# Seven buffers of exponentials, one steady place for split Q and K pieces, the router's bias on VectorE, and two jobs placed elsewhere

## What was changed

Six edits, made together. The ring P has seven buffers instead of six. A split Q or K piece lies in one place (`split`), each waiting for the store of the piece before it; the 16 pieces of the first sequence alternate between it and `turned`, the memory that later holds `yT` and `hmT`. The bias of the router's logits is added by VectorE into the second eight columns of the bank, instead of by a one-row matmul on TensorE. `load_ab` is issued at half 1 of the second slot of a sequence instead of half 24 of the first. The denominators are taken at half 11 or 3 instead of 10 or 6. ScalarE's `softmax_sum` stands ahead of the copies of its half, and VectorE's copy of the denominators behind its other work.

```diff
--- before.py
+++ after.py
@@ -29,7 +29,7 @@
     LAST = SLOTS - 1
     MAXES = 4 * KB
     KS = 3 * HD + 2
-    NP, NMX = 6, 3
+    NP, NMX = 7, 3
     LEAD = 4
     MAX_AT = 26
     EPS, SCALING = 1e-5, 1.0 / R
@@ -177,7 +177,8 @@
 
     def den_at(s):
 
-        return 10 if not tail(s - 1) and (second(s) != second(s - 1) or s % PAIRS == 2) else 6
+
+        return 11 if not tail(s - 1) and (second(s) != second(s - 1) or s % PAIRS == 2) else 3
 
 
     def blocks(s, k):
@@ -235,6 +236,14 @@
                     for m in range(group[1]):
                         NORM[kind, KB * batch + group[0] + m] = len(NORMS) - 1
 
+
+    LOGITS = {}
+    for half, done in ENDS.items():
+        s, h = divmod(half + 1, HALVES)
+        for kind, n in done:
+            if kind == "lg":
+                LOGITS.setdefault(half + (1 if s and h == den_at(s) else 2), []).append(n)
+
     def ends(half, kind):
         return [n for k, n in ENDS.get(half, ()) if k == kind]
 
@@ -265,20 +274,21 @@
         a_s, b_s = wide_f[:, 0, :, :], wide_f[:, 1, :, :]
         wr_s, br_s = sb("wr_s", [128, KT, E]), sb("br_s", [128, E])
         xT_f, xT_s = twins("xT_s", [128, 2, KT, S])
-        split = sb("split", [128, 2, 2, 512], f32r)
+        split = sb("split", [128, 2, 512], f32r)
         stack0, stack1 = sb("stack0", [128, 3, 2, S], f32r), sb("stack1", [128, 2, 2, S], f32r)
         V, P, Psum = sb("V", [128, KB, D]), sb("P", [128, NP, S]), sb("Psum", [128, 2, S])
         attT, attT_s = twins("attT", [128, KT, S])
         pv_s, den_s, spread_s = sb("pv_s", [128, 2, 512]), sb("den_s", [128, 512]), sb("spread_s", [128, 16])
         r, r_s = twins("r", [128, KB, D])
-        yT, hm, hmT = sb("yT", [128, D]), sb("hm", [128, E * R]), sb("hmT", [128, E * R])
+        (turned_f, turned), hm = twins("turned", [128, 2, D]), sb("hm", [128, E * R])
+        yT, hmT = turned_f[:, 0, :], turned_f[:, 1, :]
         mxc, mm = sb("mxc", [128, 2, MAXES]), sb("mm", [128, 2, KB])
         mrow = sb("mrow", [2 * KB, 2, 128], f32r)
         ident, ones, rank = sb("ident", [128, 128]), sb("ones", [128, 32]), sb("rank", [128, E])
         mhalf, mone, eps_s, settle = sb("mhalf", [128, 2]), sb("mone", [128, 2]), sb("eps_s", [128, 2]), sb("settle", [128, 1])
         stats, mv = sb("stats", [128, KB, 6]), sb("mv", [128, KB, 2])
         ve, nmean, rstd, nmr = sb("ve", [128, 2]), sb("nmean", [128, 2]), sb("rstd", [128, KB]), sb("nmr", [128, KB])
-        lmax, nlmax, one_row = sb("lmax", [128, 1]), sb("nlmax", [128, 1]), sb("one_row", [1, 128])
+        lmax, nlmax = sb("lmax", [128, 1]), sb("nlmax", [128, 1])
         lexp, lsum, lrec = sb("lexp", [128, E]), sb("lsum", [128, 2]), sb("lrec", [128, 4])
         eq, eqm = sb("eq", [128, E]), sb("eqm", [128, 1])
 
@@ -306,7 +316,7 @@
         part_ready, part_added, o_ready, o_added = sem("part_ready"), sem("part_added"), sem("o_ready"), sem("o_added")
         stats_done, mv_done, dev_step, nmr_done = sem("stats_done"), sem("mv_done"), sem("dev_step"), sem("nmr_done")
         y_done, t1_ready, yT_done = sem("y_done"), sem("t1_ready"), sem("yT_done")
-        lg_ready, eq_done, h_ready = sem("lg_ready"), sem("eq_done"), sem("h_ready")
+        lg_ready, bias_done, eq_done, h_ready = sem("lg_ready"), sem("bias_done"), sem("eq_done"), sem("h_ready")
         lmax_done, lexp_done, eqm_done, lrec_done, hm_done = (sem(n) for n in ("lmax_done", "lexp_done", "eqm_done", "lrec_done", "hm_done"))
         t2_ready, hmT_done, z_ready, z_added = sem("t2_ready"), sem("hmT_done"), sem("z_ready"), sem("z_added")
         out_done, out_stored = sem("out_done"), sem("out_stored")
@@ -352,6 +362,10 @@
                 return [wqk_s[:, j, n, :, :] for n in range(2)]
             return [att_parts[:, 512 * j:512 * j + 512].rearrange("p (k n) -> p k n", n=128), raw_slice(j, r_s)]
 
+        def parts(n):
+
+            return turned if n < 16 and n % 2 else split
+
         def res(b):
             return x_tail if b + 1 == B else r[:, :, :]
 
@@ -368,7 +382,7 @@
                 return (add_done, last_added)[k % 2], (ADDS_BEFORE[p] if k % 2 == 0 else 0) + max(k // 2, 1)
             return add_done, ADDS_BEFORE[p] + (k if k < 2 else k - 2) + 1
 
-        CONSTS = 4 + 4 + E
+        CONSTS = 4 + 3 + E
 
         block = ctx.enter_context(nc.Block())
 
@@ -438,7 +452,7 @@
                 hi = (Q_HI, K_HI)[kind]
                 sp.wait_ge(lo_done, n + 1)
                 sp.dma_start(qk_d[b, hi:hi + 2, 128 * g:128 * g + 128, 512 * c:512 * c + 512].rearrange("l d t -> d l t"),
-                             split[:, n % 2, :, :].bitcast(f32)).then_inc(qk_stored[n % 2], 16)
+                             parts(n)[:, :, :].bitcast(f32)).then_inc(qk_stored[n % 2], 16)
 
             def load_parts(q, i, at, signal):
                 b, h = q // PAIRS, 2 * (q % PAIRS) + i
@@ -530,7 +544,7 @@
                     load_x(*LOAD_X[half])
                 if h == 2 and p == 1 and b + 1 == B:
                     load_res(b)
-                if h == 24 and p == 0 and b:
+                if h == 1 and p == 1 and b:
                     load_ab(b)
                 if h == 2 and p == 7 and 0 < b < B - 1:
                     load_wv(b + 1)
@@ -726,8 +740,8 @@
                 if n == 0:
                     pe.wait_ge(tail_loaded, 32)
                 for kt in range(KT):
-                    pe.matmul(bank[:, 0:E], yT[:, 128 * kt:128 * kt + 128], wr_s[:, kt, :], start=(kt == 0), stop=False)
-                pe.matmul(bank[:, 0:E], one_row[:, :], br_s[0:1, :], start=False, stop=True).then_inc(lg_ready, 1)
+                    done = pe.matmul(bank[:, 0:E], yT[:, 128 * kt:128 * kt + 128], wr_s[:, kt, :], start=(kt == 0), stop=(kt == KT - 1))
+                done.then_inc(lg_ready, 1)
 
             def h(n, kt, bank):
                 if kt == 0:
@@ -895,9 +909,12 @@
 
             def hi_part(n):
                 act.wait_ge(qk_ready, n + 1)
-                if n > 1:
-                    act.wait_ge(qk_stored[n % 2], 16 * (n // 2))
-                act.activation(split[:, n % 2, 0, :], BANK["qk", n][:, :], ACT.Copy).then_inc(hi_done, 1)
+                before = n - (2 if n < 16 else 1)
+                if before == 15:
+                    act.wait_ge(qk_stored[0], 16 * 8)
+                if before >= 0:
+                    act.wait_ge(qk_stored[before % 2], 16 * (before // 2 + 1))
+                act.activation(parts(n)[:, 0, :], BANK["qk", n][:, :], ACT.Copy).then_inc(hi_done, 1)
 
             def copy_v(n):
                 act.wait_ge(v_ready, n + 1)
@@ -933,7 +950,7 @@
                 act.wait_ge(eq_done, n + 1)
                 if n > 1:
                     act.wait_ge(lrec_done, n - 1)
-                act.activation(lexp[:, :], bank[:, 0:E], ACT.Exp, bias=nlmax[:, :], accum_out=lsum[:, n % 2:n % 2 + 1]).then_inc(lexp_done, 1)
+                act.activation(lexp[:, :], bank[:, E:2 * E], ACT.Exp, bias=nlmax[:, :], accum_out=lsum[:, n % 2:n % 2 + 1]).then_inc(lexp_done, 1)
 
             def layer_norm(kind, n):
                 b, t = divmod(n, KB)
@@ -973,6 +990,8 @@
                 exp(unit, c)
                 if half % HALVES == MAX_AT and s < LAST:
                     copy_max(s + 1)
+                for n in LOGITS.get(half, ()):
+                    softmax_sum(n, BANK["lg", n])
                 if c == 1 and k == 1 and s:
                     copy_out(s - 1)
                 for kind, n in ENDS.get(half, ()):
@@ -986,8 +1005,6 @@
                         copy_hmT(n, BANK[kind, n])
                 if half in X_HIGH:
                     x_high(*X_HIGH[half])
-                for n in ends(half - 2, "lg"):
-                    softmax_sum(n, BANK["lg", n])
                 for kind, late in (("o", 7), ("z", 11)):
                     for m in range(2):
                         for n in ends(half - late + m, kind):
@@ -1062,7 +1079,7 @@
 
             def lo_part(n):
                 dve.wait_ge(hi_done, n + 1)
-                dve.tensor_tensor(split[:, n % 2, 1, :], BANK["qk", n][:, :], split[:, n % 2, 0, :].bitcast(f32),
+                dve.tensor_tensor(parts(n)[:, 1, :], BANK["qk", n][:, :], parts(n)[:, 0, :].bitcast(f32),
                                   ALU.subtract).then_inc(lo_done, 1)
 
             def reciprocal(s):
@@ -1134,14 +1151,18 @@
             def largest_logit(n, bank):
 
                 dve.wait_ge(lg_ready, n + 1)
+                if n == 0:
+                    dve.wait_ge(tail_loaded, 32)
+                dve.tensor_tensor(bank[:, E:2 * E], bank[:, 0:E], br_s[:, :], ALU.add).then_inc(bias_done, 1)
+                dve.wait_ge(bias_done, n + 1)
                 if n:
                     dve.wait_ge(lexp_done, n)
-                dve.tensor_reduce(nlmax[:, :], bank[:, 0:E], AX.X, ALU.max, negate=True).then_inc(lmax_done, 1)
-                dve.tensor_reduce(lmax[:, :], bank[:, 0:E], AX.X, ALU.max).then_inc(lmax_done, 1)
```

(9 more changed lines are left out.)

## What the kernel has to compute

```python
xq, xk, xv = x @ wq.T, x @ wk.T, x @ wv.T               # reshaped to (4, 1024, 16, 32)
probs = softmax(einsum('bqhd,bkhd->bhqk', xq, xk))      # no scale, full float32
x = layernorm(x + einsum('bhqk,bkhd->bqhd', probs, xv) @ wo.T)
logits = x @ Wr.T + br                                  # 4096 tokens x 8 experts
h = einsum('nd,erd->ner', x, A)
y = einsum('ner,eor->neo', h, B) / 64
sel = y[argmax(softmax(logits))] * max(softmax(logits)) # one expert for each token
out = layernorm(x + sel)
```

## The kernel as it stood

| what | value |
|---|---|
| median of the runs | 1546.88 us |
| the profiled execution | 1550.41 us, its span 1548.6 us |
| TensorE matmuls (PE) | 1497.6 us busy, 97% |
| GpSimd (POOL) | 1159.3 us, 75% |
| VectorE (DVE) | 928.6 us, 60% |
| ScalarE (ACT) | 776.4 us, 50% |
| chain that ended last | PE 89%, DVE 4%, issue 2%, DMA 2% |
| PE's longest waits | scores for the DMA of `mrow`: 10.5 us in 2 waits, the longest 10.0; the first projection for `xT_s`: 10.3 us, once; scores for exponentials: 2.8 us in 4 waits |
| SyncE at `load_ab`, waiting for V projections | 38.7 us in 3 waits, the longest 23.1 |
| GpSimd's sums waiting for `den` | 112.5 us in 16 waits |
| ScalarE's exponentials waiting for GpSimd's sums (L581) | 20.4 us in 14 waits |
| stores of split pieces, issue to landing | 3.5 us, median |

### One profiled run, no edit

One profiled execution on the slowest core, in us unless ns is written; L12 is line 12 of the kernel. 1 busy time (PEld: TensorE's weight loads), 2 busy tenths in 40 slices (PEclk: granted clock), 3 DMA queues, 4 the chain that ended last, 5 costly groups with the idle time before them and its releaser, 6 DMA issues.

```text
span 1548.6 us, 20627 instructions
## 1 busy us (share of the span) xinstructions
PE 1497.6 (97%) x6936; PEld 869.7 (56%) x6936; DVE 928.6 (60%) x1691; ACT 776.4 (50%) x1421; POOL 1159.3 (75%) x654
## 2 busy tenths in 40 slices
PE   6999999999799999999999999999999999999998
PEld 5755556666455656556655655555655555554354
DVE  6756667665365655655566555566556666554633
ACT  3455656555354454545546445545555555445232
POOL 0367879999598777877889987778988898879401
PEclk9999999999899999999999999999999999999999
DMA  7354635554321322327342323315523222211001
GB/s 223 104 141 151 202 88 142 148 159 141 103 71 48 96 84 76 116 70 232 96 129 64 90 69 103 103 55 163 159 83 103 49 49 63 50 34 36 7 14 41
DMA packets 80217, 153.15 MB, mean 99 GB/s; under 512 B 19040, under 2 KB 26224, under 8 KB 79728
## 3 DMA queue, kind: packets, MB, share of 16 engines
q1 hardware_dynamic: 78720, 150.24, 33.6%
q0 software_dynamic: 336, 1.07, 0.2%
q10 hardware_dynamic: 1056, 0.52, 0.1%
HBM read 102.52 MB, written 48.49 MB: 98 GB/s over the span
## 4 chain that ended last, share of the span: by engine, by line
PE 89%; DVE 4%; issue 2%; DMA 2%; ACT 1%; POOL 1%; SPq 0%; POOLq 0%; ACTq 0%
PE w L670 16%; PE sc L801 15%; PE pv L813 15%; PE mx L791 15%; PE w L749 6%; PE w L736 6%; PE w L705 6%; PE mx L764 2%; DVE mxc L1020 2%; PE mx L729 1%; PE w L713 1%; PE mx L749 1%; DMA xT_s_f<-xT 1%; PE mx L721 1%; DMA stack<-mrow 1%
## 5 line engine op out<-in xcount | busy, mean ns | idle before, releaser
L1020 DVE TENSOR_REDUCE mxc<-mx 128x1 f32<-128x512 f32 x1024 | 685.0, 686 | 495.7 <-PE mx L791 493.3
L894 ACT ACTIVATE P<-sc 128x512 f32<-128x512 f32 x1024 | 598.7, 597 | 559.4 <-PE sc L801 528.1
L581 POOL TENSOR_TENSOR Psum<-Psum,P 128x1024 f32<-128x1024 f32 x296 | 695.9, 2380 | 30.0 <-ACT P L894 27.6
L801 PE MATMUL sc<-stack 98*128 98x512 f32 x1024 | 542.7, 532 | 13.6 <-DMA stack<-mrow 10.5
L791 PE MATMUL mx<-stack 96*128 96x512 f32 x1024 | 407.2, 403 | 5.2 <-ACT lexp L936 1.9
L801 PEld LDWEIGHTS sc<-stack 98*128 98x128 f32 x1024 | 194.6, 190 | 149.7 <-issue 82.7
L791 PEld LDWEIGHTS mx<-stack 96*128 96x128 f32 x1024 | 196.1, 192 | 119.3 <-issue 68.0
L813 PE MATMUL pv<-P,V 128*32 128x512 f32 x2048 | 250.3, 607 | 0.0
L578 POOL TENSOR_TENSOR Psum<-P 128x1024 f32<-128x1024 f32 x50 | 118.3, 2382 | 142.0 <-PE mx L764 112.5
L670 PE MATMUL w<-xT_s,wqk_s 128*128 128x512 f32 x624 | 198.1, 408 | 10.3 <-DVE xT_s L1037 10.3
L670 PEld LDWEIGHTS w<-xT_s,wqk_s 128*128 128x128 f32 x624 | 115.9, 191 | 73.0 <-issue 49.3
(11 more groups left out here) (149 smaller groups left out, 1074.5 us busy)
## 6 DMA issues: line engine op xcount, KB each, us to landing
stack<-qk_parts SPq DMA_DIRECT2D x186, 256.0 KB, 4.3
qk_parts<-split SPq DMA_DIRECT2D x64, 512.0 KB, 3.5
wqk_s<-wqk_parts SPq DMA_DIRECT2D x24, 512.0 KB, 4.6
xT_s_f<-xT SPq DMA_DIRECT2D x8, 1024.0 KB, 5.9
den_s<-den_parts SPq DMA_DIRECT2D x124, 64.0 KB, 2.1
r_f<-x SPq DMA_DIRECT2D x3, 2048.0 KB, 10.5
out<-r_f SPq DMA_DIRECT2D x12, 512.0 KB, 3.3
wide<-wv_parts SPq DMA_DIRECT2D x2, 2048.0 KB, 9.6
```

What stands on the lines that cost most here:

```text
L581: pool.tensor_tensor(sums(s)[:, i, :], sums(s)[:, i, :], P[:, unit % NP, :], ALU.add).then_inc(add_done, 1)
L801: pe.matmul(sc[c][:, :], stack(s, i)[0:KS, 0, 128 * kb:128 * kb + 128], stack(s, i)[0:KS, 1, 512 * c:512 * c + 512], start=True, stop=True ...
L894: act.activation(P[:, unit % NP, 512 * c:512 * c + 512], sc[c][:, :], ACT.Exp).then_inc(exp_done, 1)
L1020: dve.tensor_reduce(mxc[:, q % 2, at:at + 1], BANK["max", g][:, :], AX.X, ALU.max).then_inc(mx_done, 1)
```

## Measured

The kernel needs nearly the same time, 0.41% less.

The changed kernel takes 1541.63 us (median of 20 runs, 1535.39 to 1545.99), the kernel before 1547.8 us (20 runs). The ratio is 0.9959, 95% interval 0.9951 to 0.9968: 6.3 us faster, where 19 were forecast.

A forecast was written before the change was run, and what follows sets the result against it. TensorE, busy for 97% of the span, was taken to bound the kernel. The terms summed as 10 + 3 + 8 + 1 - 3 = 19 us faster, so 1528 us, with a range of 1519 to 1539 us.

The forecast's parts named there:

- The moved load: At the seam between two slots: moving the experts' weights' load behind the maxima removes TensorE's 9.97 us wait, 10.0 us gained.
- 3.2 us of slow clock: After that seam's stall: TensorE's granted clock of 0.71 instead of 1.00 for 11 us, 3.2 us more gained.
- The bias matmuls: In each tile's logits: they hold TensorE 0.32 us, 10 us over 32 tiles, 8 counted because of the closing stretch.
- The earlier denominators: Half 3 for 6: GpSimd begins sooner, TensorE loses nothing as GpSimd idles some 6 us ahead; 1 us with the seventh buffer.
- The store's wait: A piece waits for the store before it, 3.5 us of landing, pieces some 5 us apart: 3 us of TensorE waits lost.
- the 1 us: Earlier denominators and seventh buffer mainly end ScalarE waits that TensorE hardly felt, 2.8 us in all: 1 us gained.

## Review

### Why the prediction was wrong

A slot is the work on one pair of heads (32 slots, eight for each sequence), and a half one of its 32 steps.

The forecast was 19 us faster (1528 us, 1519 to 1539), from a removed stall of 13 us, 8 us of bias matmuls, 1 us from earlier denominators and the seventh buffer, and 3 us lost to a piece's wait for the store before it. The direction was right, the size three times too large: 6.3 us, ratio 0.9959 (0.9951 to 0.9968).

**The main cause.** The change takes the denominators of most slots three halves earlier, at half 3 of the next slot instead of 6, and in slot 7 GpSimd's sum isn't finished by then. TensorE stands 6.98 us where it had stood 1.55, with half the clock for 6.8 us from 4.4 us after the stall's start. Done alone to the kernel before, in this one slot, the earlier place costs 5.7 us (ratio 1.0037, 1.0022 to 1.0052). With it came a second loss that had been foreseen but set too low: the one place for split pieces costs 5.1 us alone (ratio 1.0033, 1.0018 to 1.0047). The two gains were real, 11.3 us from the moved load and 7.4 us from the moved bias when each was done alone, added up 18.7 (no run has just these two); 18.7 less 5.7 and 5.1 is 7.9, near the 6.3 measured. In the changed kernel with the denominators of slots 6 and 7 at half 6 again and two places for the second sequence's pieces, the rest of the change gives 15.5 us (ratio 0.9900, 0.9879 to 0.9921).

**The moved load: right.** The forecast took 10.0 us of stall and 3.2 us of slow clock, as the load of the experts' weights stood in SyncE's list ahead of the maxima. Moved alone, it gave 11.3 us (ratio 0.9927, 0.9909 to 0.9945), and the clock stayed full around the end of slot 8, where the stall had been. The 3.2 us were read a little high: the window of 11 us holds 0.9 us of the stall itself, and the lower level lasted 5.4 us after it, worth an estimated 2.7.

**The bias matmuls: right.** 0.32 us a tile, 8 us counted; alone 7.4 us (ratio 0.9952, 0.9934 to 0.9969). 2 of 10 us had been left out for the closing stretch, where TensorE waits for a chain that got one more step of VectorE (0.17 us a tile). The trace agrees with leaving them out: from the start of slot 31 it shows no gain (134.98 us against 134.44), in single executions with 9.8 and 2.9 us at the lower clock.

**The earlier denominators: the step that failed.** The prediction said that they "cost TensorE nothing, as GpSimd sits idle for some 6 us ahead of them". That is so in later slots: in slot 12 of the kernel before, GpSimd's sum ended 4.1 us into the slot, and its next one started at 11.3 us, after the denominators. (In the changed kernel it started at 10.6 us, waiting for exponentials instead: little sooner.) But it was taken for all slots. The row on that wait, 112.5 us in 16 waits, counts only the slots in which GpSimd waited at all, with one of 20.1 us among them; in slots 5 and 6 it didn't wait, and in slot 7 only 1.4 us.

Slots 4 to 6 last 36.5, 35.7 and 35.7 us in the kernel before, and in each GpSimd has 14 sums of 2.38 us and 2.65 us of normalising, 36.0 us: as much work as the slot is long. In slot 4 it also stood idle for 5.9 us, waiting for exponentials. From then on it stays some 9 us late: its last sum ends 8.9, 8.9 and 9.0 us into slots 5, 6 and 7. In slots 5 and 6 the denominators come at half 10 (11 in the changed kernel), 10.7 us in, after that end, so nothing shows there. Slot 7 is the first behind these that takes them earlier: half 6 comes some 7.5 us into it, half 3 only 3 us. In the kernel before slot 7 began at 321.73 us, and GpSimd's timeline shows its work for slot 6 without a gap, up to 330.69:

```profile
299.65 11.79 POOL L581 TENSOR_TENSOR Psum<-Psum,P 128x1024 f32<-128x1024 f32 x5
311.52 2.65 POOL L613 TENSOR_TENSOR attT_f<-pv_s,den_s 64x512 f32<-64x512 f32 x2
314.24 16.45 POOL L581 TENSOR_TENSOR Psum<-Psum,P 128x1024 f32<-128x1024 f32 x7
```

TensorE's wait for that very sum was in its list of waits:

```profile
PE mx L764 <- POOL Psum L581: 1.6, 1, 1.6
```

A wait of 1.6 us for the last event of a busy engine is no small number where the instruction that waits is about to be placed earlier; it says that all of the shift will be waited for. The page "Perfetto Trace Analysis" of the Trainium skill (Optimization Strategy) says that the most-contended engine can change between the regimes of a kernel. The trace agrees in part: in the changed kernel GpSimd was busy for 35.15 of slot 6's 35.38 us, against 75% over its span, but TensorE was busy for all 35.38 us there; which of them holds the other up shows in the wait in slot 7.

**GpSimd's lag is paid once, at the first dependence that asks for it.** This is why mending one stall gave so little. The stalls in slot 7 let GpSimd catch up. In the changed kernel, which stalls at half 3 of slot 7, the sum of slot 7 ended 3.9 us into slot 8, and TensorE hardly waited for it (0.21 us). With slot 6's denominators at half 6 again, slot 7's wait behind the store of a split piece grew instead (TensorE's from 2.61 to 4.55 us), and the sum again ended early, 3.4 us into slot 8. With that wait gone too it ended 10.2 us into slot 8, where the denominators were still taken at half 3: TensorE waited 6.39 us, and the kernel was no faster than the change (ratio 0.9953). Only with slot 7's denominators also at half 6 did slots 7 to 9 fall from 138.0 to 130.1 us.

**The store's wait: right in kind, too small.** A split piece now waits for the store of the one before; 3 us were taken for that, from stores that land after 3.5 us and pieces 5 us apart. Alone, this edit costs 5.1 us, and the median wasn't the case that counts. In slot 7 a store is issued just behind a load of 2 MB, and in the kernel before it already took 11.2 us to land, which cost nothing as the next piece, 8.6 us later, had its own place (DMA issues around 345 us: count, KB, us from issue to landing):

```profile
r_f<-x SPq DMA_DIRECT2D x1, 2048.0 KB, 10.3
qk_parts<-split SPq DMA_DIRECT2D x1, 512.0 KB, 11.2
```

With one place ScalarE stood 5.3 us before the next copy when this edit was made alone, and 3.2 us in the changed kernel, where the store landed after 9.8 us. The page "DMA: Bandwidth & Descriptors" (Issuing engines are not separate DMA queues) of the Trainium skill says that DMAs of all issuing engines run on the same 16 DMA engines and interleave. That this store takes three times the median of its kind beside the load agrees with it, though SyncE issues both here, and no run takes the load away.

**What stays open.** The two gains add up to 18.7 us, and the change with its three losses mended gives 15.5; their intervals overlap. Small waits at half 3 of slots 3, 19 and 22 (1.2, 1.0 and 1.1 us in the changed kernel) and more time at the lower clock in the closing stretch (6.5 to 13.0 us in the six traces with the bias on VectorE, 2.7 to 9.7 in the other four) would go that way, but neither was tested. Neither the seventh buffer nor the new order in ScalarE's and VectorE's lists was tried by itself, so what they are worth isn't known, and the 1 us that the forecast took for the buffer and the early denominators wasn't measured alone. The stall in slot 7 needs neither of them, since it came with six buffers and the old order.

### What to carry to other kernels

Before moving a consumer earlier, look at the producer's slack in each stage, not at its mean wait over the kernel: where the producer has no idle time and the consumer already waits a little, the whole shift becomes a wait. An engine at 75% over the span can be full for three stages in a row, and its lag then shows at one dependence after another as each is mended, so such stalls have to be removed together and not judged one by one. And when two buffers become one, price the wait by the slowest transfer beside the largest load in that stretch, not by the median.

### What the hardware showed

TensorE's granted clock fell to the lower of its two levels (1.2 of 2.4 GHz) during its long stalls and stayed there for a while after TensorE went on: with the 9.97 us stall of the kernel before (403.9 to 413.9 us) from 409.1 to 419.3, with the 6.98 us stall of the changed one (321.1 to 328.1 us) from 325.5 to 332.3. At half the clock, the 5.4 and 4.2 us of it behind the stalls' ends cost an estimated 2.7 and 2.1 us. In the run with one number of the schedule changed, the wait grew from 1.55 to 6.01 us, or by 4.5, and the kernel's time by 5.7 us; the interval, 3.4 to 8.0 us, is too wide to show the extra there.
